# Selective-scan and experts kernel: carries by DMA, first chunks of phase two loaded in the last unit, pieces moved

**Profile.** One profiled execution on the slowest core, in us unless ns is written; L12 is line 12 of the kernel. 1 busy time (PEld: TensorE's weight loads), 2 busy tenths in 40 slices (PEclk: granted clock), 3 DMA queues, 4 the chain that ended last, 5 costly groups with the idle time before them and its releaser, 6 DMA issues. The chain is left out here.

```text
span 4071.7 us, 57029 instructions
## 1 busy us (share of the span) xinstructions
PE 3550.3 (87%) x18464; PEld 2396.1 (59%) x18464; DVE 3572.0 (88%) x3179; ACT 2988.0 (73%) x5882; POOL 3159.6 (78%) x1469
## 2 busy tenths in 40 slices
PE   6889898988888988888898989888888669999998
PEld 3566666666665666656666666666665555555554
DVE  0899999999999999999999999999999956666666
ACT  4898889889998999899989988989898731111110
POOL 1899999999999999999999999999999930000000
PEclk9999999989999999999999999999998979999999
DMA  4566677666767666666667666665666652111210
GB/s 142 195 228 225 211 235 242 236 230 228 235 219 234 238 239 230 227 236 225 221 230 240 240 233 223 226 232 203 235 213 220 213 188 88 62 62 63 91 38 16
DMA packets 343972, 793.46 MB, mean 195 GB/s; under 512 B 31960, under 2 KB 159456, under 8 KB 338432
## 3 DMA queue, kind: packets, MB, share of 16 engines
q1 hardware_dynamic: 343680, 789.95, 57.2%
HBM read 710.15 MB, written 79.69 MB: 194 GB/s over the span
## 5 line engine op out<-in xcount | busy, mean ns | idle before, releaser
L1159 POOL TENSOR_TENSOR c_sb<-state,c_sb 128x1024 f32<-128x1024 f32 x1024 | 2397.9, 2373 | 68.5 <-DVE state L1076 68.0
L635 PEld LDWEIGHTS y_ps<-ident,c_sb 128*128 128x128 f32 x8192 | 975.9, 146 | 412.3 <-issue 245.3
L635 PE MATMUL y_ps<-ident,c_sb 128*128 128x128 f32 x8192 | 1109.5, 282 | 58.1 <-POOL c_sb L1159 55.8
L893 ACT ACTIVATE decay<-delta,neg_a 128x1024 f32<-128x1024 f32 x912 | 1036.0, 1140 | 156.1 <-DVE state L1076 147.6
L1076 DVE TENSOR_TENSOR_SCAN state<-decay,carry,u_ps 128x1024 f32<-128x1024 f32 x456 | 1058.1, 2339 | 20.0 <-PE u_ps L625 9.2
L1076 DVE TENSOR_TENSOR_SCAN state<-decay,u_ps 128x1024 f32<-128x1024 f32 x456 | 1031.7, 2280 | 20.1 <-PE u_ps L625 9.0
L883 ACT ACTIVATE dxs<-dxT,bT 128x128 f32<-128x128 f32 x2688 | 819.4, 390 | 3.1
L1054 DVE TENSOR_TENSOR u_ps<-dx,u_ps 128x1024 f32<-128x1024 f32 x576 | 697.9, 1212 | 60.9 <-PE u_ps L597 59.7
L625 PE MATMUL u_ps<-ident,dxs 128*128 128x128 f32 x2688 | 395.5, 295 | 213.3 <-DVE state L1076 140.0
L1351 POOL TENSOR_SCALAR rs<-mv 128x4 f32<-128x4 f32 x32 | 7.3, 228 | 718.1 <-DVE mv L1524 718.1
L552 PE MATMUL work<-win,tap_diag 128*128 128x512 f32 x1024 | 496.9, 603 | 35.9 <-ACT delta L837 21.9
(11 more groups left out here) (134 smaller groups left out, 3836.2 us busy)
## 6 DMA issues: line engine op xcount, KB each, us to landing
c_sb<-bc_rows SPq DMA_DIRECT2D x1024, 512.0 KB, 6.1
decay<-bc_rows SPq DMA_DIRECT2D x112, 512.0 KB, 4.0
win<-xi_all SPq DMA_DIRECT2D x24, 1030.0 KB, 8.2
xi_all<-io SPq DMA_DIRECT2D x64, 256.0 KB, 4.2
y_half<-ys SPq DMA_DIRECT2D x64, 256.0 KB, 4.8
z_all<-io SPq DMA_DIRECT2D x64, 256.0 KB, 5.7
y_fwd<-y_half SPq DMA_DIRECT2D x64, 256.0 KB, 6.1
y_all<-ys SPq DMA_DIRECT2D x64, 256.0 KB, 4.6
```

The lines of the kernel that those rows point to most:

```text
L635: last = nc.tensor.matmul(y_ps[:, k * P:(k + 1) * P], c_sb[:, r % CRING, k * P:(k + 1) * P], ident[:, :], is_transpose=True, start=(n == 0 ...
L893: nc.scalar.activation(decay[:, s % DECAYS, :], delta[:, g % 2, :], ACT.Exp, scale=neg_a[:, unit_of(u)[2], m, n:n + 1]).then_inc(decay_rea ...
L1159: nc.gpsimd.tensor_tensor(out=c_sb[:, s % CRING, :], in0=state[:, s % RING, :], in1=c_sb[:, s % CRING, :], op=ALU.mult).then_inc(hc_ready, 1)
```

**Timings so far.**

- median of 3 runs: 4084.93 us (4073.02 to 4085.05)
- profiled execution: 4073.5 us, span 4071.7 us
- VectorE busy: 3572.0 us (88%)
- TensorE busy: 3550.3 us (87%)
- GpSimd busy: 3159.6 us (78%)
- ScalarE busy: 2988.0 us (73%)
- granted TensorE clock, mean: 0.948

**Task.**

```python
xz = jnp.einsum('bld,ed->ble', xn, in_proj_w)
...
# _mamba_dir, once per direction
xc = jax.nn.silu(_causal_dwconv(xi, conv_w, conv_b))
delta = jax.nn.softplus(jnp.einsum('blr,dr->bld', dt, dtproj_w) + dtproj_b)
def step(h, inp):
    xt, dlt, bt, ct = inp
    h = jnp.exp(dlt[:, :, None] * A) * h + (dlt * xt)[:, :, None] * bt[:, None, :]
    return (h, jnp.einsum('bdn,bn->bd', h, ct))
...
y = ys.transpose(1, 0, 2) + Dp * xc
return y * jax.nn.silu(z)
...
y = 0.5 * y_f + 0.5 * y_b[:, ::-1]
return jnp.einsum('bld,ed->ble', y, out_proj_w) + residual
...
expert_out = jnp.einsum('td,edh->teh', x, expert_w) + expert_b[None, :, :]
out = jnp.einsum('te,teh->th', combine_w, expert_out)
```

**Change tried.** Carries are copied by a DMA of one column (128 partitions of 4 bytes), issued by SyncE three steps later, with a semaphore for each ring slot; the copies on ScalarE are gone. The buffers ident, tap_diag, xb, io, win, xc and ys outlive phase one; in the last unit, y, z and x of chunks 0 and 1 and the output weights are loaded into those no longer used, from step 20 on. The waits for the last stores stand now ahead of the load of chunk 2. Phase two builds no identity of its own, runs both first Silus together, gates chunk 1 ahead of the router weights of chunk 0, and does three expert pairs ahead of the second projection. Step 4 is now driven by GpSimd, step 8 by TensorE and VectorE; 15 or so positions of pieces differ by one or two steps.

```diff
--- before.py
+++ after.py
@@ -28,34 +28,37 @@
 RING = 4
 CRING = 6
 LAG = 3
-POOL_STEPS = (2, 15, 20, 24, 35, 49, 53)
-ACT_STEPS = (7, 8, 10, 12, 21, 23, 26, 27, 30, 31, 36, 40, 42, 44, 46, 47, 54, 55, 60, 62, 63)
+CARRY_LAG = 3
+POOL_STEPS = (2, 4, 15, 20, 24, 35, 49, 53)
+ACT_STEPS = (7, 10, 12, 21, 23, 26, 27, 30, 31, 36, 40, 42, 44, 46, 47, 54, 55, 60, 62, 63)
 FRONT = 4
 
 DX_AT = ((1, 3), (18, 17), (32, 33), (50, 51))
-PRE_AT = ((0, 2), (16, 16), (35, 35), (52, 53))
+PRE_AT = ((0, 1), (16, 16), (35, 35), (52, 53))
 EXPS_AT = (2, 16, 35, 54)
-POLY_AT = (3, 20, 36, 55)
-TIMES_AT = (4, 20, 36, 55)
+POLY_AT = (3, 20, 36, 54)
+TIMES_AT = (5, 20, 36, 55)
 LN_AT = (6, 21, 37, 56)
-SOFT_AT = (7, 22, 39, 57)
-ADD_AT = (7, 26, 40, 56)
+SOFT_AT = (7, 22, 38, 57)
+ADD_AT = (7, 26, 39, 56)
 CONV = ((3, 0, (0,)), (4, 0, (1, 2)), (5, 0, (3,)), (9, 1, (0,)), (10, 1, (1, 2)), (11, 1, (3,)), (11, 2, (0,)), (12, 2, (1, 2)),
         (13, 2, (3,)), (13, 3, (0,)), (14, 3, (1, 2)), (15, 3, (3,)), (20, 4, (0,)), (20, 4, (1, 2)), (21, 4, (3,)), (24, 5, (0,)),
         (24, 5, (1, 2)), (25, 5, (3,)), (25, 6, (0,)), (26, 6, (1, 2)), (27, 6, (3,)), (28, 7, (0,)), (29, 7, (1, 2)), (30, 7, (3,)))
-CONV_TAKEN_AT = (5, 11, 13, 15, 21, 26, 28, 29)
+CONV_TAKEN_AT = (5, 10, 13, 15, 21, 26, 28, 29)
 SILU_AT = 30
 TURN_AT = 37
 XDBL_AT = 40
-TURN_B_AT = 48
+TURN_B_AT = 50
 XI_AT = (56, 59, 59, 60)
 Z_AT = ()
-Z_NEXT_AT = (0, 1, 6, 9)
+Z_NEXT_AT = (0, 2, 6, 9)
 Z_LATE_AT = (56, 59, 62, 60)
 SKIP_AT = (14, 31, 43, 63)
 FWD_LOAD_AT = (1, 11, 32, 43)
 FWD_ADD_AT = ((5, 8), (20, 30), (37, 39), (59, 61))
 CATCH_UP_AT = (6, 6, 6, 7)
+CHUNK_LOAD_AT = (20, 23, 26, 29, 34, 37)
+W_OUT_AT = 48
 
...
-def carries_until(s):
+def carries_through(s):
 
     u, j = divmod(s, SPU)
-    return (u + 1) // 2 * SPU + (j if u % 2 == 0 else 0) if s > 0 else 0
+    whole, part = (u + 1) // 2, 0 if u % 2 else j // RING + 1
+    return 16 * (whole * (SPU // RING) + part)
 
...
+        def kept(name, shape):
+            return ctx.enter_context(nc.sbuf_tensor(name, shape, fp32))
+
+        ident = kept("ident", [P, P])
+        tap_diag = kept("tap_diag", [P, CT, TAPS, P])
+        xb = kept("xb", [P, TT, DM])
+        io = kept("io", [P, CT, T])
+        win = kept("win", [P, 2, CT, T + HALO])
+        xc = kept("xc", [P, 2, CT, TC])
+        ys = kept("ys", [P, TC])
+        y2 = xc[:, 0, :, :].rearrange("p (s h) (w e) -> p s (h w) e", s=2, w=2)
+        z2 = win[:, :, :, 0:T]
+        xr2 = tap_diag[:, :, :, :].rearrange("p (s a) (b k) n -> p s (a b) (k n)", s=2, b=2)
+        w_out2 = xb[:, :, :]
+        in_loaded = [sem(f"in2_loaded{k}") for k in (0, 1)]
+        w_out_loaded = sem("w_out_loaded")
+        y_stored = sem("y_stored")
+        z_stored = [sem(f"z_stored{m}") for m in range(CT)]
+
...
+                def save_carry(s):
+
+                    u, j = divmod(s, SPU)
+                    m, n = divmod(j, NS)
+                    at = TC - 1 if unit_of(u)[2] == 0 else 0
+                    sp.wait_ge(scan_done, s + 1)
+                    sp.dma_start(carry[:, m, n:n + 1], state[:, s % RING, at:at + 1]).then_inc(carry_saved[s % RING], 16)
+
...
+                def load_chunk(part):
+
+                    c, what = divmod(part, 3)
+                    if part == 0:
+                        for m in range(CT):
+                            sp.wait_ge(z_stored[m], 16 * (NCH - 2))
+                        sp.wait_ge(skip_added, CT * (NU - 1))
+                        sp.wait_ge(dx_ready, CT * (NU - 1))
+                        freed(sp, ("conv", NU - 1, 2 * CT - 2))
+                        freed(sp, ("conv", NU - 1, 2 * CT - 1))
+                    if what == 0:
+                        sp.dma_start(y2[:, c, :, :], y_dram[c].rearrange("p (t e) -> p t e", e=DI)).then_inc(in_loaded[c], 16)
+                    if what == 1:
+                        sp.dma_start(z2[:, c, :, :], z_dram[c].rearrange("p (m t) -> p m t", t=T)).then_inc(in_loaded[c], 16)
+                    if what == 2:
+                        sp.dma_start(xr2[:, c, :, :], x_chunk[c, :, :, :]).then_inc(in_loaded[c], 16)
+
+                def load_w_out():
+
+                    full(sp, ("turn", front_of(NU - 1), 1))
+                    sp.dma_start(w_out2, out_w.rearrange("(k p) e -> p k e", p=P)).then_inc(w_out_loaded, 16)
 
...
                     load_c(u, j, s)
+                    if s >= CARRY_LAG and (s - CARRY_LAG) // SPU % 2 == 0:
+                        save_carry(s - CARRY_LAG)
                     if s + AHEAD < STEPS and pool_driven(s + AHEAD):
                         load_b(s + AHEAD)
...
+                    if v is None and j in CHUNK_LOAD_AT:
+                        load_chunk(CHUNK_LOAD_AT.index(j))
+                    if v is None and j == W_OUT_AT:
+                        load_w_out()
 
                 steps(unit)
                 for p, m, at in z_pieces(NU - 1)[1]:
                     if at + 3 >= SPU:
                         store_z(p, m)
                 store_y(GROUPS - 1)
-                sp.wait_ge(y_stored, 32 * GROUPS)
-                for m in range(CT):
-                    sp.wait_ge(z_stored[m], 16 * NCH)
 
...
-                    if s > 0 and (s - 1) // SPU % 2 == 0 and j not in (SILU_AT + 1, SILU_AT + 2):
-                        save_carry(s - 1)
...
                     if j == SILU_AT:
                         if v is not None:
-                            silu_xc(v, (0, 1))
-                        if u % 2 == 0:
-                            save_carry(s)
-                        if v is not None:
-                            silu_xc(v, (2, 3))
-                        if u % 2 == 0:
-                            save_carry(s + 1)
-                        if v is not None:
+                            silu_xc(v, (0, 1, 2, 3))
                             nc.scalar.preload_act_table_set(EXP_AND_LOG)
...
                         dve.wait_ge(decay_ps_ready, pool_until(s + 1))
                         dve.wait_ge(pool_drive_done, pool_until(s + 1))
                         wait(dve, hc_ready, s - RING + 1)
-                        wait(dve, carry_saved, max(carries_until(s - RING + 1), u // 2 * SPU + j + 1 if u % 2 else 0))
+                        if s >= RING:
+                            dve.wait_ge(carry_saved[s % RING], carries_through(s - RING))
                         nc.vector.tensor_tensor_scan(state[:, s % RING, way], u_ps[s % 2][:, way], decay[:, s % DECAYS, way],
                                                      first, ALU.mult, ALU.add).then_inc(scan_done, 1)
...
             def load(c, slot):
                 for dst, src in ((y, y_dram), (z, z_dram)):
-                    sp.dma_start(dst[:, slot, :, :].rearrange("p t n -> p (t n)"), src[c, :, :]).then_inc(in_loaded[slot], 16)
+                    sp.dma_start(dst[:, slot, :, :], src[c, :, :].rearrange("p (t n) -> p t n", n=T)).then_inc(in_loaded[slot], 16)
                 sp.dma_start(xr[:, slot, :, :], x_chunk[c, :, :, :]).then_inc(in_loaded[slot], 16)
 
-            load(0, 0)
-            sp.dma_start(w_out[:, :, :], out_w.rearrange("(k p) e -> p k e", p=P)).then_inc(w_loaded, 16)
             sp.dma_start(w_gate[:, :, :], gate_w.rearrange("(k p) e -> p k e", p=P)).then_inc(w_loaded, 16)
             sp.dma_start(b_gate[:, :], gate_b.partition_broadcast(P)).then_inc(w_loaded, 16)
             sp.dma_start(b_exp[:, :], expert_b).then_inc(w_loaded, 16)
-            load(1, 1)
             for e in range(NE):
                 sp.dma_start(w_exp[:, :, e * DM:(e + 1) * DM], expert_w[e].rearrange("(k p) e -> p k e", p=P)).then_inc(e_loaded, 16)
+            sp.wait_ge(y_stored, 2 * 16 * CT * NCH)
+            for m in range(CT):
+                sp.wait_ge(z_stored[m], 16 * NCH)
             sp.wait_ge(v_ready, 2)
             load(2, 0)
 
...
             def body(c, slot):
                 more = exists(c, 1)
+                first = isinstance(c, int) and c == 0
+                if first:
+                    pairs(c, slot, 0, range(0, 3))
                 if more:
                     project(c + 1)
-                pairs(c, slot, 0)
+                pairs(c, slot, 0, range(3 if first else 0, EP))
 
...
-            pe.wait_ge(made, 2)
             turn(0, 0)
-            pe.wait_ge(w_loaded, 16 * 4)
+            pe.wait_ge(w_out_loaded, 16)
             project(0)
             transpose(0, 0)
+            pe.wait_ge(w_loaded, 16 * 3)
             router(0, 0)
             turn(1, 1)
             pe.wait_ge(e_loaded, 16 * NE)
...
             silu(0, 0)
+            silu(1, 1)
+            nc.scalar.preload_act_table_set(EXP_AND_LOG)
             head(0, 0)
-            silu(1, 1)
             run(act, body)
 
...
-            dve.wait_ge(made, 2)
             gate(0, 0)
             residual(0, 0)
             moments(0, 0, 0)
             norm(0, 0, 0, v)
-            dve.wait_ge(w_loaded, 16 * 4)
+            dve.wait_ge(w_loaded, 16 * 3)
             logits(0)
```

(33 more changed lines are left out.)

**Estimate beforehand.** GpSimd, the fullest engine, was taken to pace the scan phase. Scan phase 0, border -14, plus a little from the freer ScalarE gave -20 us: 4064 us, range 4030 to 4096, faster 0.55.

**Effect.** Slower: a run takes 0.66% more time than it did.

The changed kernel takes 4107.32 us (median of 6 runs, 4101.79 to 4110.18) against 4080.07 us before, run beside it. The ratio is 1.0066, 95% interval 1.0052 to 1.0079: slower by 27 us. The profiled execution took 4108.52 us.

A forecast was written before the change was run, and what follows sets the result against it.

The forecast's parts named there:

- GpSimd as the pace maker: Scan phase: GpSimd, busy 195.57 of 200 us, sets the pace, with VectorE (192.81) close behind; a unit takes 198.8 us.
- its eighth drive: Scan phase: one more GpSimd drive costs 2.37 us per unit; between 32 us less and 38 us more over 16 units.
- halving the idle time: Scan phase: GpSimd's 4.4 us idle per unit falls to about 2, so a unit stays at 198.8 us, no change.
- The worst case that was named: Scan phase: GpSimd's idle time stays, the extra drive costs the full 38 us, less 14 at the border: 4109 us.
- The carries: Scan phase: moving carries off ScalarE frees about 6.2 us of work per unit; transfers land within three steps, over 9 us.
- the freer ScalarE: Scan phase: pays only as fewer late matmuls (VectorE waits 44.3 us for the B row); a little gain beyond the border's 14.
- The border: Between phases: transposes start near 3302.5 instead of 3314.45, chain moves about 11 us, reordering gives some 3 more: 14 us.

**Why the prediction was wrong.**

The kernel was forecast at 4064 us, 20 us faster, in a range up to 4096; it measured 4107.32 us, 27 us slower than the 4080.07 of before (ratio 1.0066).

The main cause is one number. The scan phase runs 16 units of 64 steps, and the transposes of the B rows moved from step 48 to step 50 of each unit. With that move alone the kernel before takes 4110.07 us instead of 4077.75 (ratio 1.0077, 1.0061 to 1.0094); with that move alone taken out of the changed kernel, its ratio to the kernel before falls from 1.0066 to 1.0028. Without it the kernel would still have been slower than before by about 11 us, and not 20 us faster, since two other terms of the sum, an added operation on GpSimd and the transfers of the carries, came out worse than was forecast.

Step by step:

- **The moved pieces were left out of the sum.** This is the step that failed. The prediction priced the carries, the drives and the border of the two phases, and took the positions of eight pieces (short operations that prepare the next unit at fixed steps), each shifted by a step or two, as nothing, without a reason. All eight alone make the kernel before slower by as much as the whole change does (ratio 1.0077, 1.0057 to 1.0097), and the one move of the B rows makes it just as slow. What it does is not work but timing. TensorE's granted clock falls from full to half speed near step 49 in both kernels. Where it came back within 4 us at these steps in the kernel before, it now stays there for 17 to 20 us in nine units between 400 and 3200 us. Matmuls of the next steps take twice as long (1.9 us for eight transposes instead of 1.0), the scan of step 54 waits 3.0 us for its drive, and the engine that sets the pace, GpSimd, runs out of work (busy for 1.21 of 4 us there). The scans of step 54 come 28.7 us late over the 16 units of the changed kernel, 31.1 us with the one move in the kernel before, and 0.2 us without the move in either. Why the clock comes back so late stays open: TensorE is idle around these steps for nearly as long in either order (3.8 us in six steps with the move, 3.9 without it, in the changed kernel).
- **GpSimd as the pace maker, and its eighth drive.** GpSimd was to make one more drive (the input of a scan) in each unit, 2.37 us of work. It is the fullest engine, as was said, but it isn't a wall. The bounds were 32 us less if its idle time went to nothing and 38 us more if all of it stayed, and the forecast was zero, by halving the idle time. Alone the drive costs 9 us (4091.11 against 4082.39); taken out of the changed kernel it gives back 14. In the kernel with the drive alone GpSimd's idle time fell from 66 to 48 us in 2800, by a quarter and not by half. So this term was mis-sized by about 10 us. The worst case that was named, all idle time staying, gave 4109 us, near the measured time, but for another reason: it put the loss down to this drive.
- **The carries.** The last column of each state, kept for the next unit, was to be copied by a transfer instead of by ScalarE; that was to free ScalarE, shorten the waits for TensorE, and land in time. ScalarE was freed (2502 us busy in 2800 before, 2402 after) and gained only waiting: the idle time ahead of its decays went from 132 to 295 us. And transfers didn't always land in time: the median was 5.0 us and the longest 9.2, and scans waited 26 us for them between 400 and 3200 us. They were issued late too: 110 of the 512 more than 3 us after their scan had ended, the last of them after 6.9. SyncE issues in order, and its waits ahead of B row loads, which stand in the same order, last up to 11.1 us. Moving the carries alone costs the kernel before 6 us (ratio 1.0015, 1.0001 to 1.0028), where 6 us of gain were written down for the freer ScalarE; putting them back on ScalarE in the changed kernel gave back about 4 us, with intervals that overlap. The Trainium skill, DMA: Bandwidth & Descriptors, section "Rules for kernel authors", says that small transfers are mostly overhead; the 512-byte carries agree, with 1.6 us at the shortest and 5.0 us as the median, where 512 KB loads in the same queue took 6.0.
- **The border was right.** At the border, the second phase was to start without waiting for the last stores and its first loads; 14 us were forecast. In the two profiled executions phase two ends 13.4 us sooner after the last copy, and the border alone makes the kernel 12 us faster (4063.37 against 4075.59, ratio 0.9972). It leaves phase one as it was.

The parts don't add up exactly. Alone they come to +27 us for the moved pieces (31 by the ratio), +9 for the drive, +6 for the carries and -12 for the border, which is +30 us, near the 27 measured. But undone in the changed kernel the one move gives back 15.5 us and not 32, though the 28.7 us at step 54 are gone; and what is left (ratio 1.0028) is 11 us slower than before, where the other parts alone come to about 3. That late drives, late transfers and late matmuls hide in the same waits may be part of it and isn't shown; why drive, carries and border together are 8 us slower than their sum stays open.

**What to carry to other kernels.**

In a schedule where four engines are each 87 to 98% busy, as in this scan phase, a piece of a microsecond moved by two steps is not free: count it as a change of its own and time it alone. Look for where TensorE idles and whether its granted clock comes back soon after; a stretch at half clock is paid by everything behind it. When an engine isn't the one that sets the pace, freeing it can give no more than waiting; here a copy of 0.2 us on it was cheaper, by 6 us over the kernel, than a transfer that lands after 5.

**What the runs showed of the hardware.**

The half clock of TensorE has no fixed cost here. Between 400 and 3200 us it falls at steps 48 to 50 in 13 of 14 units of the kernel before, for less than 4 us each time, and in all 14 of the changed kernel, in nine of them for 17 to 20 us. One number in the schedule makes the long stretches come and go. The time at half clock over these 2800 us is 277 us before and 388 after, and the mean granted clock 0.95 against 0.93. A transfer of 4 bytes in each of 128 partitions, from SBUF to SBUF, took 1.6 to 9.2 us to land, in a queue that carries 228 GB/s beside it; a 512 KB load in the same queue took 6.0 us.
